# Layer norm in two passes: row sums with the residual sum, centred squares on ScalarE

**Trace summary.** How to read it: one execution, slowest core, us unless ns; L and a number is a source line. 1 busy time by engine, 2 the same in 40 slices (tenths; PEclk the granted TensorE clock), 3 DMA queues, 4 the chain that set the end, 5 groups by cost and what they waited for, 6 DMA issues and landing times.

```text
span 612.5 us, 9091 instructions
## 1 busy us (share of the span) xinstructions
PE 595.4 (97%) x3082; PEld 507.3 (83%) x3082; DVE 456.5 (75%) x1025; ACT 246.6 (40%) x421; POOL 118.6 (19%) x116
## 2 busy tenths in 40 slices
PE   9999999999999999999999999999999999999963
PEld 7888888888888888888888888888888888888852
DVE  4834777777787787778777777778777877878685
ACT  4633344443343434343344434434344434335232
POOL 1303021030403112040313103040311204030011
PEclk9999999999999999999999999999999999999986
DMA  9994103619091552809073371809055280203011
GB/s 291 176 155 56 14 1 125 82 68 137 0 194 11 157 48 74 132 25 181 0 178 28 132 74 68 137 0 199 7 162 44 87 119 36 101 0 139 1 69 69
DMA packets 152241, 54.73 MB, mean 89 GB/s; under 512 B 133796, under 2 KB 133796, under 8 KB 152228
## 3 DMA queue, kind: packets, MB, share of 16 engines
q1 hardware_dynamic: 152064, 54.54, 44.4%
q10 hardware_dynamic: 164, 0.03, 0.0%
HBM read 37.78 MB, written 16.78 MB: 89 GB/s over the span
## 4 chain that ended last, share of the span: by engine, by line
PE 95%; DVE 4%; ACT 0%; issue 0%; POOL 0%; DVEq 0%
PE ring L874 63%; PE p_bank L781 15%; PE o_bank L781 7%; PE ring L803 3%; PE pt_bank L899 2%; PE rk_bank L781 2%; PE rk_bank L912 1%; DVE stats L678 1%; DVE x_res L673 1%; PE p_bank L809 1%; PE pt_bank L781 0%; DVE s_sb L586 0%; ACT x_res L426 0%; DVE u_lo L490 0%; DVE mean_var L689 0%
## 5 line engine op out<-in xcount | busy, mean ns | idle before, releaser
L326 POOL TENSOR_TENSOR xt_lo<-xt_raw,xt_hi 128x512 fp32r<-128x512 f32 x64 | 82.1, 1295 | 323.5 <-ACT xt_hi L393 323.4
L874 PE MATMUL ring<-xt_hi,tri_lo 128*128 128x512 f32 x320 | 124.6, 389 | 0.0
L874 PE MATMUL ring<-xt_hi,tri_hi 128*128 128x512 f32 x320 | 124.5, 389 | 0.0
L874 PE MATMUL ring<-xt_lo,tri_hi 128*128 128x512 f32 x320 | 124.5, 389 | 0.0
L357 ACT CAST y_hi<-ring 128x512 fp32r<-128x512 f32 x128 | 75.2, 588 | 108.2 <-PE ring L874 105.1
L490 DVE TENSOR_TENSOR y_lo<-ring,y_hi 128x512 fp32r<-128x512 f32 x128 | 88.5, 692 | 33.1 <-ACT y_hi L357 27.4
L874 PE MATMUL ring<-wvo_hi,xt_hi 128*128 128x512 f32 x256 | 102.9, 402 | 0.0
L874 PE MATMUL ring<-wvo_hi,xt_lo 128*128 128x512 f32 x256 | 100.4, 392 | 0.0
L874 PE MATMUL ring<-wvo_lo,xt_hi 128*128 128x512 f32 x256 | 99.9, 390 | 0.0
L781 PE MATMUL p_bank<-y_hi,xt_hi 128*128 128x256 f32 x256 | 73.7, 288 | 0.0
L781 PE MATMUL p_bank<-y_hi,xt_lo 128*128 128x256 f32 x256 | 72.3, 282 | 0.0
(11 more groups left out here) (158 smaller groups left out, 856.7 us busy)
## 6 DMA issues: line engine op xcount, KB each, us to landing
x_in<-in_x_dram SPq DMA_DIRECT2D x64, 256.0 KB, 6.7
x_res<-in_x_dram SPq DMA_DIRECT2D x16, 1024.0 KB, 5.4
out_dram<-x_res SPq DMA_DIRECT2D x64, 256.0 KB, 2.0
x_res<-in_L_gnn_W_lang_dram SPq DMA_DIRECT2D x4, 256.0 KB, 3.8
w_o_raw<-in_L_gnn_W_O_dram SPq DMA_DIRECT2D x4, 256.0 KB, 5.4
x_res<-in_L_gnn_W_grav_dram SPq DMA_DIRECT2D x4, 256.0 KB, 6.0
x_in<-in_L_gnn_W_V_dram SPq DMA_DIRECT2D x4, 256.0 KB, 6.9
mask<-in_adj_dram ACTq DMA_DIRECT2D x2, 16.0 KB, 5.6
```

The costliest lines, as they stand in the source:

```text
L326: nc.gpsimd.tensor_tensor(xt_lo[parity][:, c, :], xt_raw[:, c, :], xt_hi[parity][:, c, :], ALU.subtract).then_inc(xt_lo_done, 1)
L874: done = nc.tensor.matmul(dst[:], lhs_t, rhs, start=m == 0, stop=m == len(terms) - 1)
```

**Old kernel.**

| what | value |
|---|---|
| median of three runs | 614.3 us (614.12 to 614.67) |
| the profiled execution | 614.37 us, its span 612.5 us |
| TensorE busy (matmul) | 595.4 us, 97% of the span |
| VectorE busy | 456.5 us, 75% |
| ScalarE busy | 246.6 us, 40% |
| GpSimd busy | 118.6 us, 19% |
| chain that ended last, by engine | TensorE 95%, VectorE 4% |
| one statistics instruction on VectorE (128x512) | 694 ns |
| one normalization on ScalarE (128x512) | 810 ns |

**Task.**

```python
z_l = h @ W_lang.T;  z_g = h @ W_grav.T;  v = h @ W_V.T
zn  = z_l / max(norm(z_l), 1e-8)
A_l = max(zn @ zn.T, 0) * not_eye
d2  = max(sq + sq.T - 2 * (z_g @ z_g.T), 0)          # sq: row sums of z_g * z_g
A_g = exp(-d2 / (2 * sigma**2)) * not_eye
K   = w_l * rows_to_one(A_l * adj) + (1 - w_l) * rows_to_one(A_g * adj)
out = (K @ v) @ W_O.T
x   = layernorm(h + out)      # (x - mean) / sqrt(var + 1e-5) over the 512 features, no affine part
```

**Modification.** The residual sum is written as a scalar-tensor-tensor instruction that also gives the sum of each row. VectorE scales that to the negative mean, ScalarE squares the centred tile (`Square` with the negative mean as its bias) and accumulates the row sums of the squares, and VectorE makes the variance out of them. The statistics instruction and its aggregation are gone. The new instructions stand in ScalarE's program between the copies out of the banks.

```diff
@@ -425,6 +427,15 @@
                 def scale_and_shift(buf, t):
                     nc.scalar.activation(buf[:, t, :], buf[:, t, :], ACT.Identity,
                                          scale=rstd[:, t:t + 1], bias=shift[:, t:t + 1]).then_inc(normed, 1)
+
+                def squares(t):
+
+                    if finish:
+                        act.wait_ge(mean_ready, T * (i - 1) + t + 1)
+                        if t:
+                            act.wait_ge(sum_sq_ready, T * (i - 1) + t)
+                        nc.scalar.activation(centred[:], x_res[1 - parity][:, t, :], ACT.Square, bias=neg_mean[:, t:t + 1],
+                                             accum_out=sum_sq[:, t:t + 1]).then_inc(sum_sq_ready, 1)
 
                 def normalize(t):
 
@@ -456,12 +467,23 @@
                 take_hi("u", 0)
                 take_next(0)
                 save_p(0)
+                if tail:
+                    for t in range(T):
+                        squares(t)
+                        if t:
+                            normalize(t - 1)
+                    normalize(T - 1)
+                    return
                 take_next(1)
+                squares(0)
                 take_next(2)
+                squares(1)
                 if not last:
                     take_hi("u", 1)
                     take_next(3)
+                    squares(2)
                     save_p(1)
+                    squares(3)
                     normalize(0)
                     take_hi("u", 2)
                     normalize(1)
@@ -670,31 +694,26 @@
                             dve.wait_ge(x_res_loaded[1 - parity], loads_of(i - 1, 1 - parity))
                         dve.wait_ge(o_ready, T * (i - 1) + t + 1)
                         r = x_res[1 - parity][:, t, :]
-                        nc.vector.tensor_add(r, o_bank_of(t, tail)[:], r).then_inc(o_added, 1)
-
-                def layer_stats(t):
+                        nc.vector.scalar_tensor_tensor(r, o_bank_of(t, tail)[:], 1.0, r, ALU.mult, ALU.add,
+                                                       accum_out=row_sum[:, t:t + 1]).then_inc(o_added, 1)
+
+                def row_mean(t):
                     if finish:
                         dve.wait_ge(o_added, T * (i - 1) + t + 1)
-                        nc.vector.bn_stats(stats[:, t, :], x_res[1 - parity][:, t, :]).then_inc(stats_ready, 1)
-
-                def wait_for_stats():
-
-                    if finish:
-                        dve.wait_ge(stats_ready, T * i)
-
-                def layer_moments(t0=0, t1=T):
-
-                    if finish:
-                        for t in range(t0, t1):
-                            nc.vector.bn_aggr(mean_var[:, t, :], stats[:, t, :]).then_inc(moments_ready, 1)
-                        dve.wait_ge(moments_ready, T * (i - 1) + t1)
-                        nc.vector.tensor_scalar_add(var_eps[:, t0:t1], mean_var[:, t0:t1, 1], LN_EPS).then_inc(var_ready, 1)
+                        nc.vector.tensor_scalar_mul(neg_mean[:, t:t + 1], row_sum[:, t:t + 1],
+                                                    -1.0 / D).then_inc(mean_ready, 1)
+
+                def layer_variance(t0=0, t1=T):
+
+                    if finish:
+                        dve.wait_ge(sum_sq_ready, T * (i - 1) + t1)
+                        nc.vector.tensor_scalar(var_eps[:, t0:t1], sum_sq[:, t0:t1], 1.0 / D, LN_EPS, ALU.mult,
+                                                ALU.add).then_inc(var_ready, 1)
 
                 def layer_shift(t0=0, t1=T):
                     if finish:
                         dve.wait_ge(rstd_ready, i + t0)
-                        nc.vector.scalar_tensor_tensor(shift[:, t0:t1], mean_var[:, t0:t1, 0], -1.0, rstd[:, t0:t1],
-                                                       ALU.mult, ALU.mult).then_inc(shift_ready, 1)
+                        nc.vector.tensor_mul(shift[:, t0:t1], neg_mean[:, t0:t1], rstd[:, t0:t1]).then_inc(shift_ready, 1)
 
                 take_lo("y", LANG, 3)
                 take_lo("y", LANG, 0)
@@ -718,33 +737,30 @@
                 take_lo("u", 0)
                 turn_next(0)
                 add_residual(0)
-                layer_stats(0)
+                row_mean(0)
                 if tail:
-                    dve.wait_ge(stats_ready, T * (i - 1) + 1)
-                    layer_moments(0, 1)
                     for t in range(1, T):
                         add_residual(t)
-                        layer_stats(t)
-                        dve.wait_ge(stats_ready, T * (i - 1) + t + 1)
-                        layer_moments(t, t + 1)
+                        row_mean(t)
+                        layer_variance(t - 1, t)
                         layer_shift(t - 1, t)
+                    layer_variance(T - 1, T)
                     layer_shift(T - 1, T)
                     return
                 turn_next(1)
                 add_residual(1)
-                layer_stats(1)
+                row_mean(1)
                 turn_next(2)
                 turn_next(3)
                 if not last:
                     take_lo("u", 1)
                 add_residual(2)
-                layer_stats(2)
+                row_mean(2)
                 if not last:
                     add_residual(3)
-                    layer_stats(3)
-                    wait_for_stats()
+                    row_mean(3)
                     add_transposed(0)
-                    layer_moments()
+                    layer_variance()
                     layer_shift()
                     add_transposed(1)
                     norms()
```

More of the change, by code:

```diff
@@ L162, in graph_attention_kernel @@
         kt_lo = sb("kt_lo", [P, T, P], F32R)
-        stats = sb("stats", [P, T, 6])
-        mean_var = sb("mean_var", [P, T, 2])
+        row_sum = sb("row_sum", [P, T])
+        neg_mean = sb("neg_mean", [P, T])
+        sum_sq = sb("sum_sq", [P, T])
+        centred = sb("centred", [P, D])
         var_eps = sb("var_eps", [P, T])
@@ L207, in graph_attention_kernel @@
         o_ready, o_added = sem("o_ready"), sem("o_added")
-        stats_ready, moments_ready = sem("stats_ready"), sem("moments_ready")
+        mean_ready, sum_sq_ready = sem("mean_ready"), sem("sum_sq_ready")
         var_ready = sem("var_ready")
```

**Predicted.** TensorE was taken to bound the middle and VectorE's chain the end; gains of 1.1 and 0.35 us gave 614.3 - 1.45 = 612.85 us. With possible TensorE waits in the middle, the forecast was 613.2 us, between 612.4 and 615.4.

**Effect.** Change in run time: -0.37%.

| | before | after |
|---|---|---|
| median | 614.2 us (613.4 to 614.67, 6 runs) | 611.88 us (611.13 to 612.67, 6 runs) |
| ratio | | 0.9963, 95% interval 0.995 to 0.9976 |
| the profiled execution, its span | 614.37 us, 612.5 us | 611.13 us, 609.4 us |

The change made the kernel 2.3 us faster. The two profiles lie 3.1 us apart, because the profile after is that of the quickest of its six runs. So 0.8 us of what the two profiles show is not in the medians, and has to be kept apart from the change.

The account below looks back on a forecast made before the run.

Parts of the forecast that it names:

- the last full iteration: VectorE's own chain decides from there: less 0.70 us statistics and 0.29 us moments, plus a scaling, 1.1 us net gain.
- the middle is TensorE's: In the middle TensorE sets the time; 0.70 us less statistics per iteration counts only at the end or where TensorE waits.
- the cost in the middle: In each of 14 middle iterations, TensorE waits 0 to 0.15 us before its fourth attend.
- the slip of the copy: In the middle, ScalarE's square of 0.8 to 0.95 us delays the first u bank's copy by 0.3 to 0.5 us.
- the wait in the closing rounds: In the four closing rounds, waits for ScalarE and GpSimd leave some 0.35 us of gain.
- the wait for the square: In the closing rounds, the variance waits for ScalarE's square, about as long as a normalization (1.56 us for two), plus accumulator.
- The wait for GpSimd: In the closing rounds, the shift waits for GpSimd at once instead of a round later; no separate size given.
- the sum without any cost: Whole kernel with the gains at the end and no wait in the middle: 614.3 - 1.45 = 612.85 us.
- the feared wait: TensorE waiting 0.2 to 0.3 us per middle iteration, 3 to 4 us, ending at 616 us; chance of slower 0.14.

**Why the kernel got faster, and where the prediction was wrong.**

**The main cause.** The gain is made after the middle, in the last full iteration and in the four closing rounds, one for each tile of the last group, where TensorE soon runs out of other work and VectorE's own instructions, with a few of GpSimd's between them, follow one another to the end. From the last full iteration's inner products to the finished attention kernel of the last group the chain fell from 24.88 to 23.58 us, and from the first closing residual sum to the end from 11.29 to 10.62 us: 1.30 + 0.67 = 1.97 us of the 2.3 us. With two passes in those places alone the kernel took 612.34 us against 614.37 us. With two passes in the 14 middle iterations alone it took 613.83 us against the same 614.37 us (ratio 0.9985 to 1.0003), no difference that can be told from none. With the statistics of before put back in the closing rounds alone it took 612.82 us, its stretch from the inner products to the attention kernel stayed at 23.59 us, and the stretch from the first closing residual sum to the end took 11.3 us again.

**Right: the middle is TensorE's.** The prediction said that 0.70 us less of statistics per tile would count only at the end. The middle took 537.5 us in both profiles, though VectorE's busy time fell from 456 to 416 us.

**Wrong: the cost in the middle.** The prediction added some 0.35 us to its sum of 612.85 us, because ScalarE now squares a tile before it copies the first u bank, and that copy starts a chain (u_lo, third residual sum, fourth attend) with 0.45 us of slack. The step that failed is the slip of the copy, put at 0.3 to 0.5 us. Measured against TensorE's transposes of the same iteration, the copy went from starting 0.50 us ahead of them to 0.43 us ahead, a slip of 0.07 us, and 0.40 us of slack were left: TensorE waited in none of the 14 iterations. The terms of the slip were mis-sized. The square with its accumulator holds ScalarE 0.71 us (from 298.29 to the copy's start at 299.00 us), not 0.8 to 0.95 us: its rows of 0.72 and 0.19 us overlap each other and the copy. VectorE's transposes, which the preceding copy waits for, came 0.51 us earlier rather than 0.4 us. And the square began 0.02 us ahead of the transposes' end, where the copy had begun 0.12 us behind it: 0.71 - 0.51 - 0.14 is the slip, within 0.01 us. That the slack was read rightly is shown by a second square put in at that place: the copy then slipped by 0.86 us, the attend by 0.51 us, it waited in all 14 iterations, and the kernel took 619.71 us.

**Wrong in size: the last full iteration.** The prediction put it at 1.1 us: 0.70 us of a statistics ahead of the norms, 0.29 us of moments, less the scaling of a column, and a little from the statistics just before, until TensorE's transposes limit it. It gave 1.30 us. The mechanism was right, and the parts were others. The second pair of transposes began 9.14 us after the inner products instead of 9.54 us, a gain of 0.40 us that was put down as a little; there it waited for ScalarE's copy and no longer for VectorE. From the clamped squared norms (`sq_clamped`) to `vec_hi` 1.36 us passed instead of 1.86 us: the statistics of 0.70 us gave only 0.50 us, because VectorE then waited 0.19 us for GpSimd's `vec`, which had run beside the statistics before. From there to the u_lo behind the layer norm 3.07 us passed instead of 3.49 us, 0.42 us for the aggregations and the shorter variance.

**Wrong: the wait in the closing rounds.** The prediction put them at 0.35 us, because the variance would wait for the square on ScalarE and the shift for GpSimd at once. They gave 0.67 us. The step that failed is the wait for the square. The square of one tile ran beside the residual sum of the next, and its sum was there before VectorE came to the variance: in the first round at 600.52 us, with the variance at 600.80 us, so no wait for it is in the profile. The wait for GpSimd is there, 0.66 us a round, and takes most of the gain in the rounds that have it: 1.69 us from one residual sum to the next instead of 1.80 us. The first round, which has neither wait, fell from 1.74 to 1.21 us, and makes most of the 0.67 us. The last stretch, from the fourth sum on, got 0.1 us longer.

**Not foreseen: TensorE's rate at the start and at the last transposes.** In the profiled runs TensorE's first weight product took 8.34 us before and 7.68 us after, and the four transposes of the last attention kernel 1.13 us (granted clock 0.50) and 0.67 us (1.00). These 1.14 us are why those two runs lie 3.1 us apart while the layer norm gave 1.97 us. With the statistics of before put back in the closing rounds alone, the weight product took 8.40 us and the transposes 1.13 us, with the same end of the last full iteration, so the change does not always bring the faster rate. It may be what makes it possible. The mean granted clock over the whole kernel was 0.991 or 0.992 in 6 of 23 executions of the three kernels with two passes in the last full iteration, and at most 0.990 in all 33 that were listed beside them with the statistics there. Those six were the quickest of their kernels by 0.6 us or more, and both that were profiled (the change itself, and two passes at the end only) have the faster start and the faster transposes. Without the two among its six, the median of the change is 612.19 us, 2.0 us under before, which is the 1.97 us of the layer norm. So the 0.35 us that are left of the measured gain probably come from these executions; what brings them about stays open.

The measured 611.88 us lies below the range, whose lower end, 612.4 us, was only 0.45 us under the sum without any cost: the range left room for the feared wait, and hardly any for a gain larger than the sum. The forecast of 613.2 us was 1.32 us too high: 0.35 us for the wait in the middle, 0.20 us in the last full iteration, 0.32 us in the closing rounds, 0.35 us that came with TensorE's rate or stay open, and 0.1 us because before measured 614.2 us and not 614.3 us.

**What to carry to other kernels.**

A change that unloads an engine off the critical path pays only in the stretches where that engine is the path, and here these were the last 40 us of 612 us; cut the chain that ended last into stretches between the same two pieces of work in both profiles, and the one that holds the gain stands out. Work that is added to an idle engine costs nothing until its place in that engine's order delays something with a deadline, so look up that deadline: here 0.4 us of slack were left, and one square more cost about 0.6 us in every iteration. Price a new instruction by the time to the next one's start, not by the sum of its rows.

**What the runs showed of the hardware.**

An operation that also gives a row sum shows two rows on either engine. On VectorE the sum with its accumulator took 0.69 us, as the plain sum did, and a read of 0.08 us. The Trainium skill's page "VectorE: DVE Perf Modes", section "Two Vector instructions with no wait between them", says that an operation which also writes its accumulator is two instructions; this trace agrees, with 0.69 and 0.08 us. On ScalarE the read is 0.19 us long, but the square and its read together hold up the next copy by 0.71 us only.

The rate of four transposes after a long wait of TensorE did not follow the length of the wait alone: 1.13 us after 5.3 us of waiting, 0.67 us after 4.5 us in the profile after, and 1.13 us after 4.5 us in the kernel whose closing rounds had the statistics of before, and in the one with a second square. No run lengthens that wait by itself, and what decides the rate was not found.
